# Filler matmuls ahead of the expert stage, and a different order of work behind the recurrence

## What was changed

Three things are changed.

1. Filler matmuls. Before, a slot with a GRU step whose planned columns were under 1,536 got fill matmuls that waited for the GRU's own sums to be read. This rule goes. In its place slots 87, 88, 89 and 90 get five fill matmuls each, 256 columns wide, into bank bM[0], with no wait.
2. `LAST`, the table of the last tile, is moved forward: its first operations by 1 slot, the quantised input by 2, all behind it by 2 or 3. With it, `BLOCK_AT[3]` goes from 290 to 287.
3. On POOL, from slot 256 on, the low parts of the experts (`act_lo`) stand in front of the router's and the tiles' work of the same slot, not behind it.

```diff
-LAST = Tile(2, 2, 3, 7, 7, 8, (9, 12, 15), 0, 0, 1, 1, 2, 17, 22, 22, 24, 24, (26, 26), 26, 28, (29, 30, 31, 32), 33)
+LAST = Tile(1, 1, 2, 5, 5, 6, (7, 10, 13), 0, 0, 1, 1, 2, 15, 19, 19, 21, 21, (23, 23), 23, 25, (26, 27, 28, 29), 30)
...
-PACE, FAT, FAT_EVERY, TAIL_PACE, STREAM = 1900, 6144, 0, 2048, 1536
+PACE, FAT, FAT_EVERY, TAIL_PACE = 1900, 6144, 0, 2048
...
+    for t in range(BLOCK_AT[0] - 3, BLOCK_AT[0] + 1):
+        pe[t] = [Piece("fill", t, 5)]
     t, credit = BLOCK_AT[0] + 1, 0
...
-        columns = attn_columns(t) + sum(256 if p.kind == "gu" else 512 for p in todo)
-        if t < T and columns < STREAM:
-            todo.append(Piece("fill", t, -(-(STREAM - columns) // 256)))
...
                 if kind == "fill":
 
-                    bank, read = (bZ, "z_done") if c % 8 == 0 else (bR, "r_done")
-                    e.wait_ge(S[read], c + 1)
                     for _ in range(part):
-                        e.matmul(bank[:, 256:512], identb[:, :], whh_hi[:, 0, 0:256], start=False, stop=False, skip_group_check=True)
+                        e.matmul(bM[0][:, 0:256], whh_hi[:, 0, 0:P], whh_hi[:, 0, 0:256], start=True, stop=True)
...
+                if t >= T:
+                    experts(t)
                 for B, q in blocks_at(t):
                     router(q, B, t)
                 for n, s in tiles_at(t):
                     attn(s, n, t)
-                experts(t)
+                if t < T:
+                    experts(t)
```

## The computation

```python
def cell(h, x):                       # 256 steps in a row
    i_r, i_z, i_n = jnp.split(x @ W_ih + b_ih, 3, axis=-1)
    h_r, h_z, h_n = jnp.split(h @ W_hh + b_hh, 3, axis=-1)
    r, z = jax.nn.sigmoid(i_r + h_r), jax.nn.sigmoid(i_z + h_z)
    n = jnp.tanh(i_n + r * h_n)
    return (1.0 - z) * n + z * h
# "attn": two bitlinear layers (rms_norm, activation_quant, ternary weights)
gate, up = jnp.split(bitlinear(h, w_gate, norm_gate), 2, axis=-1)   # 256 -> 2*704
x = x + bitlinear(gate * jax.nn.sigmoid(gate) * up, w_down, norm_down)
# conv over time, then router and experts
scores = jax.nn.softmax(xc @ gate_w.T, axis=-1); topk_w, topk_ids = lax.top_k(scores, 6)
out = sum_e c_e[:, None] * (silu(xc @ g_e.T) * (xc @ u_e.T)) @ w2_e.T   # 16 experts, I = 176
x = x + out + swiglu(xc, sw13, sw2)
```

## The kernel as it stood

| | |
|---|---|
| median of 3 runs | 595.85 us (595.79 to 598.74) |
| profiled execution, own time | 597.17 us |
| its span in the trace | 595.3 us |
| mean granted TensorE clock | 0.846 of full speed |
| busy PE / DVE / ACT / POOL | 92% / 68% / 45% / 35% |
| PE granted clock, 40 slices | 8655555555558999999999999999999999779999 |

### One profiled run, no edit

The page is one execution under the profiler, slowest core; times in us unless marked ns, Lnnn a source line. Parts: engine busy times, 40 slices in busy tenths (PEclk is TensorE's granted clock), DMA queues, the critical chain, the costliest instruction groups (busy, mean ns, idle before and its releaser), DMA issues.

```text
span 595.3 us, 25751 instructions
## 1 busy us (share of the span) xinstructions
PE 546.9 (92%) x10438; PEld 507.9 (85%) x10438; DVE 404.0 (68%) x1774; ACT 265.1 (45%) x1223; POOL 210.4 (35%) x404
## 2 busy tenths in 40 slices
PE   7899997687779999999999999999999999879996
PEld 5799886565669999999999999999999998778995
DVE  4666756657655687778777768777777676454654
ACT  4455555455433454454444544544444434222332
POOL 0344445654611243224132323241334235332332
PEclk8655555555558999999999999999999999779999
DMA  8234343232200212001101020012020111102321
GB/s 324 99 92 143 126 155 89 82 91 68 76 7 2 39 40 73 21 30 34 53 3 58 29 64 31 30 29 65 4 57 21 40 44 47 28 0 56 88 57 34
DMA packets 26791, 36.16 MB, mean 61 GB/s; under 512 B 4848, under 2 KB 19376, under 8 KB 26544
## 3 DMA queue, kind: packets, MB, share of 16 engines
q1 hardware_dynamic: 26240, 33.72, 18.9%
q10 hardware_dynamic: 432, 0.79, 0.4%
HBM read 30.63 MB, written 3.87 MB: 58 GB/s over the span
## 4 chain that ended last, share of the span: by engine, by line
PE 74%; DVE 11%; ACT 6%; issue 4%; DMA 2%; POOL 2%; SPq 1%; POOLq 0%; DVEq 0%; ACTq 0%
PE bM L627 18%; PE bR L523 15%; PE bZ L523 13%; PE bO L647 9%; PE bN L531 8%; PE bM L505 4%; DVE h L904 3%; PE bA L573 2%; DVE act L1068 2%; DVE act L1071 2%; DVE act L1076 2%; ACT h_mul L710 2%; ACT steps L713 1%; PE bO L505 1%; ACT act L784 1%
## 5 line engine op out<-in xcount | busy, mean ns | idle before, releaser
L523 PE MATMUL bR<-h,whh_hi 128*128 128x16 f16 x2048 | 149.5, 175 | 30.1 <-DVE h L904 28.1
L627 PE MATMUL bM<-xc_hi,w13s 128*128 128x256 f32 x800 | 173.4, 297 | 0.3 <-DVE act L1071 0.3
L523 PEld LDWEIGHTS bR<-h,whh_hi 128*128 128x128 f16 x2048 | 110.7, 99 | 54.7 <-DVE h L904 42.7
L1209 POOL TENSOR_TENSOR act_lo<-act,act_hi 128x256 fp32r<-128x256 f32 x100 | 74.1, 742 | 169.9 <-ACT act_hi L779 77.7
L627 PEld LDWEIGHTS bM<-xc_hi,w13s 128*128 128x128 f32 x800 | 127.7, 196 | 1.2 <-DVE act L1071 0.5
L708 ACT ACTIVATE n_mul<-bR 128x8 f32<-128x8 f32 x256 | 46.5, 182 | 168.7 <-PE bR L523 168.5
L523 PE MATMUL bZ<-h,whh_hi 128*128 128x16 f16 x2048 | 117.5, 172 | 0.0
L627 PE MATMUL bM<-xc_lo,w13s 128*128 128x256 f32 x400 | 100.7, 295 | 2.5 <-POOL xc_lo L1200 2.5
L523 PEld LDWEIGHTS bZ<-h,whh_hi 128*128 128x128 f16 x2048 | 98.6, 98 | 0.0
L904 DVE TENSOR_TENSOR_SCAN h<-h_mul,steps 128x24 f16<-128x24 f32 x256 | 58.4, 228 | 56.5 <-ACT steps L713 56.1
L884 DVE TENSOR_TENSOR_SCAN n_sum<-n_mul,bN 128x24 f32<-128x24 f32 x256 | 51.4, 201 | 55.1 <-ACT n_mul L708 51.6
(11 more groups left out here) (185 smaller groups left out, 1081.3 us busy)
## 6 DMA issues: line engine op xcount, KB each, us to landing
stage<-in_w SPq DMA_DIRECT2D x37, 256.0 KB, 2.7
wt<-c_scratch SPq DMA_DIRECT2D x80, 64.0 KB, 2.7
gi_scratch<-gis SPq DMA_DIRECT2D x7, 384.0 KB, 3.3
gi<-gi_scratch SPq DMA_DIRECT2D x7, 384.0 KB, 3.5
wt<-c_scratch SPq DMA_DIRECT2D x16, 112.0 KB, 2.8
wt<-c_scratch SPq DMA_DIRECT2D x16, 96.0 KB, 2.8
wgf<-in_wgT SPq DMA_DIRECT2D x1, 1408.0 KB, 9.9
wt<-c_scratch SPq DMA_DIRECT2D x16, 80.0 KB, 2.4
```

Of the source, the lines that this page charges most:

```text
L523: mm = e.matmul(wide(sums, slot, c), wt[:, k, g * D + c * P:g * D + (c + 1) * P], h16[:, part, 12 * k + 2:12 * k + 12:3].rearrange("p (w b ...
L627: mm = e.matmul(bM[c % 3][:, 256 * g:256 * g + 256], w13s[:, f, low, g, i % NC, :], xp[:, xb, i % NC, :], start=(i == 0), stop=(i == 5))
L1209: e.tensor_tensor(act_lo[:, c % 2, :], act[:, c % 3, :], act_hi[:, c % 2, :].bitcast(F32), ALU.subtract).then_inc(S["m_lo"], 1)
```

## Measured

The edit saved 0.57% of the run time.

The changed kernel took 594.30 us (median of 22 executions, 590.68 to 597.99) against 597.33 us before (22 executions, 595.79 to 599.91). The ratio is 0.9943, with a 95% interval of 0.9923 to 0.9964: it is 0.6% faster by this ratio, and 0.5% by the two medians (3.03 us). The forecast was 590.0 us, 1.0% under 595.85 us.

The account below looks back on a forecast made before the run. TensorE was taken to bound both changed stretches, the experts' start and the tail, through idle times and half clock. Gains of 1 + 3 + 2 = 6 us from 595.85 gave 590.0 us, range 585 to 596.5.

Parts of the forecast that it names:

- The long wait for POOL's low part: Tail, 506 to 508 us: low part first removes most of the 2.8 us wait, probably the clock's fall: 3 us gained.
- The last tile three slots earlier: Tail's second stretch: about 2.5 us of third-block matmuls left to fill gaps; 2 us gained, more if clock stays up.
- The two together: Tail: 3 us from the low part first plus 2 us from moving attention three slots forward.
- The fillers: Front, slots before the experts: cost 2 us, clock rises about when experts start, slot 91 gives back 1.8 us; net 1 us.
- The sum: Whole kernel: 1 (front) + 3 (low part) + 2 (last tile) = 6 us from 595.85, so 590.0 us.
- The rival named for the slow side: Tail waits for POOL's chain, clock falls as before; fillers cost 2 us without earlier rise: about 599 us; slower 0.08.

## Review

### Why the prediction was right in the tail and wrong in the front

**What was measured, and its main cause.** The kernel became 0.6% faster (594.30 against 597.33 us, ratio 0.9943) where 1.0% was forecast. The gain is made behind the recurrence, from slot 255 on, and the larger part of it in the profile is less time at half clock. Without the fillers, the forward move of the last tile and POOL's order (the experts' low parts first) took 592.98 against 596.89 us. From slot 255 to the end, the profiles give (the first column from ACT's sigmoid of slot 255, the next three from about 0.3 us later; the last is the time that the windows of 2 us from 484 to 550 us show at half clock):

| kernel | slot 255 to end, us | TensorE busy | not busy | mean granted clock | at half clock, us |
|---|---|---|---|---|---|
| before | 112.6 | 98.24 | 14.06 | 0.93 | 13.7 |
| changed | 107.0 | 93.89 | 12.81 | 0.98 | 0 |
| changed, no fillers | 107.8 | 95.35 | 12.15 | 0.96 | 3.4 |
| last tile moved, alone | 106.8 | 94.99 | 11.51 | 0.97 | 3.4 |
| POOL's order, alone | 108.6 | 95.84 | 12.46 | 0.96 | 6.8 |

The same matmuls take 4.35 us less busy time, while the idle time is only 1.25 us shorter. Of the 5.6 us gained in this profile, over three quarters is that two stretches of about 7 us at half clock (from 508 and from 529 us) are not there. Single profiles differ by some of this. The tail of the changed kernel took 107.8 us with ten fillers a slot and 108.0 us when timed again, with some 3.4 us at half clock in each, and with the fillers alone the tail, which is then that of the kernel before, took 111.2 us, with 10.2 us at half clock.

**The long wait for POOL's low part (forecast: 3 us gained by the new order on POOL).** Right in kind and near in size. In the kernel before, TensorE waited 2.8 us for a low part behind the chain of small scalings, and then had half clock. With the new order alone the longest of these waits was 0.7 us, the clock stayed up there, and the kernel took 593.16 against 595.73 us, 2.6 us less.

**The last tile three slots earlier (forecast: 2 us, more if the clock stays up).** Alone it took 592.27 against 596.89 us: 4.6 us by the medians, 3.5 us by the ratio of 0.9941, so clearly more than the forecast. Its profile agrees with the reason I gave, left-over matmuls of the third block that fill the gaps, for a part of it: the idle time fell by about 2.5 us. The rest is clock: the second fall did not occur, and the first one, though its wait was still there with 3.1 us, was shorter.

**The two together (forecast: their sum, 5 us).** They don't add. 2.6 us and 4.6 us alone make 3.9 us together, in medians. Both act on the same half clock: of 13.7 us of it in the tail, POOL's order alone leaves 6.8 us, the earlier tile alone 3.4 us, and the two together, without fillers, also 3.4 us. The sum of 5 us was near only by luck, because one term was too small and the addition too generous.

**The fillers (forecast: 2 us paid, 3 us given back).** This is the step that failed: the forecast had the clock rise about when the experts start, and slot 91, the first with expert matmuls, shrink from 3.7 to 1.9 us. The price came out, though by luck: 1.9 us in all, but slots 87 to 89 grew by 0.28 us each (from 1.64 to 1.92 us), and slot 90 by 1.07 us (from 2.56 to 3.63 us), where I had 0.5 us for each. In the profile nothing came back. Slots 91 and 92 took 3.68 and 2.77 us, as before, slot 93 took 0.4 us more, and the clock rose at 186 us and not near 178 us. With the fillers alone the kernel took 600.33 against 596.89 us, 0.64% more by the ratio.

Two things were wrong in it. The first is the clock. I had taken "TensorE without a gap" for what raises it; in the profile TensorE was busy without a gap from 168 to 178 us and the clock stayed at 0.50. Much of what stands between the fillers is the GRU's matmuls of 4 to 16 columns and the router's of 16; that these are the reason is not shown. The second is the path through slot 91. TensorE waits there for POOL's low part of the experts' input, 0.76 us in the kernel before, and the forecast had no term for it. With ten fillers a slot the clock did rise ahead of the experts, at 173 us, and slot 91 ran at full clock, yet it lasted 3.26 us: TensorE was busy for 2.02 us and waited 1.24 us. So the rise gave back 0.4 us in this slot, where the forecast had 1.8 us. The clock fell again at 183 us, and the kernel took 595.42 us.

**The sum.** Of the 6 us forecast 3.0 us were measured. The tail gave 3.9 us in place of 5 us. The front, as the difference of the changed kernel's gain with and without fillers (3.0 and 3.9 us, in medians), lost 0.9 us in place of gaining 1 us.

**The rival named for the slow side** was that the fillers cost their 2 us with no earlier rise, and that the clock falls in the tail as before. Its first half came true in the profiles, its second did not. Timed again, the whole change gave only 595.05 against 595.73 us, ratio 0.9981 (0.9958 to 1.0005), which does not tell it from no change.

**What stays open.** Whether the fillers cost the changed kernel anything on average is not settled: the ratio is 0.9943 and, timed again, 0.9981 with them, and 0.9939 without. Five of its 22 executions took 590.7 to 591.6 us, with a mean clock of 0.857 to 0.863. The kernels without fillers, with 6 to 12 executions each, reached 591.66 us and a clock of 0.856 at most. By the mean clocks and spans (0.863 and 588.8 us against 0.846 and 594.3 us in the profiled one) I estimate some 22 us less at half clock in the quickest. The fall near 299 us makes up 7 us of that, and a rise at 173 us in place of 186 us would make up most of the rest. So perhaps the clock rises early in those and the fillers pay. None of them was profiled, so this is only argued.

The fall near 299 us is not a matter of the fillers alone. It costs 2.4 us around slot 156 in three of the four profiles with fillers (not in that of the fillers alone), and with POOL's order alone a shorter one stands there (1.2 us); the other three profiles have none. Its cause was not tested. Nor is it known why a wait of 2.2 us in the second stretch of the tail was followed by half clock in three profiles of the same tail and by none in the fourth.

**Beside the Trainium skill.** The Trainium skill, page "TensorE: Matmul & The Clock Gate", section "What's actually happening", says that the window in which TensorE's activity is watched runs free and does not restart with the kernel, so that the same kernel warms up at another point from run to run. The runs fit this: the changed kernel's clock rose at 186 us in one profile and only after 194 us in another, and twelve executions on one chip spread from 591.77 to 599.96 us. The same page, section "HAM oscillation — how this bites in real kernels", tells of a clock that falls in gaps where TensorE waits. The tail of the kernel before agrees in kind, with 2.8 us of waiting and then 0.50, a shorter wait than the 3 to 5 us of the page's example. The fall near 299 us comes where the records of the changed kernel show TensorE busy in every window from 290 us on; there page and trace differ, and the measurement decides, as far as these records, whose ends are modelled, can show that there was no gap.

### What to carry to other kernels

Look behind each gap of TensorE for the clock. Here a wait of 2.8 us was followed by 7 us at half clock; with another order on POOL alone the longest wait was 0.7 us and this half clock was gone, and in the profiles TensorE was busy 2.4 us less and idle 1.6 us less, so the clock was the larger part. Two changes that remove the same half clock do not add up: 2.6 and 4.6 us alone made 3.9 us.

Before placing fillers, look in the trace whether the clock does rise ahead of the real work (with five a slot it did not in any of three profiles, with ten it did in one) and whether it stays up. Then ask how much of the first slots is TensorE's own work: a slot that waits for another engine, here 1.24 of 3.26 us, does not get shorter by half when the clock is full. Where the clock does not rise or the slot cannot use it, fillers are a plain loss, 3.4 us here when alone. And when a kernel's clock differs from execution to execution, one profile is not the mean: compare many executions, in more than one set.

### What the runs showed of the hardware that I had not expected

- TensorE's records can show it 100% busy while the clock stays at half or falls to it: from 168 to 178 us with five fillers a slot (2.00 of 2.00 us busy at 0.50), and at 299 us, behind windows that are busy throughout from 290 us on.
- The same program, executed again, had its clock rise at 186 us or after 194 us, and with it slot 98 stood at 194.02 or 196.93 us.
- The same wait of 2.2 us in the tail was followed by 3.4 us at half clock in three profiles and by none in a fourth.
- With ten matmuls of 256 columns a slot the clock rose at 173 us in the one profile taken, with five it stayed at half up to 186 us or later in three. The first ten took 2.29 us at half clock, and ten took 1.25 us once it was up.
